# Routing of two mixture-of-experts layers in smaller groups: part of the second mixture's choice and scatters moved into the loop of 32 heads, the first mixture's choice split in two, 16 scatters of the third moved later

**Profile.** The page is one execution under the profiler, slowest core; times in us unless marked ns, Lnnn a source line. Parts: engine busy times, 40 slices in busy tenths (PEclk is TensorE's granted clock), DMA queues, the critical chain, the costliest instruction groups (busy, mean ns, idle before and its releaser), DMA issues. The chain is left out here.

```text
span 1382.2 us, 25401 instructions
## 1 busy us (share of the span) xinstructions
PE 1119.8 (81%) x7220; PEld 812.5 (59%) x7221; DVE 773.1 (56%) x2743; ACT 501.8 (36%) x1333; POOL 564.0 (41%) x852
## 2 busy tenths in 40 slices
PE   5467999999999946999967799858987865799960
PEld 4355877777777733666645576524554533588850
DVE  5758373124444435877537454474777743755546
ACT  0245311123333312666631144312765532144430
POOL 4561037603333335655405344420221556455540
PEclk9998699999999977999977999955999976899985
DMA  9689943213333353110001244351000112356647
GB/s 407 166 276 282 340 152 110 102 45 106 106 108 108 108 230 131 48 62 17 2 0 71 87 129 135 107 214 71 2 2 2 48 64 80 98 160 163 163 146 254
DMA packets 92377, 169.37 MB, mean 123 GB/s; under 512 B 11287, under 2 KB 70825, under 8 KB 91305
## 3 DMA queue, kind: packets, MB, share of 16 engines
q1 hardware_dynamic: 72585, 107.63, 25.6%
q0 software_dynamic: 17664, 48.91, 9.8%
q10 hardware_dynamic: 2043, 11.75, 2.1%
HBM read 82.64 MB, written 85.61 MB: 122 GB/s over the span
## 5 line engine op out<-in xcount | busy, mean ns | idle before, releaser
L1957 PE MATMUL bank<-weights,xT 128*128 x832 | 239.8, 411 | 0.5 <-ACT xT L2036 0.4
L1811 POOL DMA_INDIRECT slots_out<-weights,y_rows x128 | 122.6, 958 | 137.6 <-DVE y_rows L2175 93.5
L1805 POOL DMA_INDIRECT slots_in<-xn_wide,row_in x112 | 110.1, 983 | 117.1 <-DVE xn_wide L1638 83.9
L1957 PEld LDWEIGHTS bank<-weights,xT 128*128 128x128 f32 x832 | 141.9, 190 | 24.8 <-issue 1.2
L1811 POOL DMA_INDIRECT slots_out<-pack,y_rows x80 | 76.5, 957 | 149.8 <-DVE y_rows L2175 142.4
L2036 ACT COPY xT<-bank 128x256 f32<-128x256 f32 x208 | 77.4, 372 | 115.8 <-PE bank L1949 115.6
L1318 PE MATMUL bank<-ctx,weights 32*128 32x256 f32 x512 | 84.9, 453 | 39.5 <-DVE weights L1422 25.2
L1422 DVE TENSOR_REDUCE weights<-bank 128x2 f32<-128x512 f32 x128 | 85.7, 684 | 28.7 <-PE bank L1318 28.0
L1908 PE MATMUL bank<-weights,rows 128*128 128x256 f32 x256 | 75.5, 410 | 29.7 <-DVE x L2134 29.7
L1372 ACT ACTIVATE weights<-bank 128x512 f32<-128x512 f32 x128 | 72.6, 596 | 66.5 <-PE bank L1326 66.5
L2152 DVE TENSOR_TENSOR weights<-weights,bank 128x128 f32<-128x128 f32 x128 | 36.8, 288 | 104.6 <-ACT weights L2040 104.6
(11 more groups left out here) (408 smaller groups left out, 2518.2 us busy)
## 6 DMA issues: line engine op xcount, KB each, us to landing
slots_in<-xs_wide SPq DMA_DIRECT2D x16, 2112.0 KB, 18.9
weights<-slots_in SPq DMA_DIRECT2D x96, 132.0 KB, 2.3
xs_wide<-slots_in SPq DMA_DIRECT2D x72, 132.0 KB, 2.2
rows<-slots_out SPq DMA_DIRECT2D x16, 512.0 KB, 3.4
xn_wide<-slots_out SPq DMA_DIRECT2D x16, 512.0 KB, 4.9
weights<-in_l_gu SPq DMA_DIRECT2D x1, 7040.0 KB
pack<-slots_in SPq DMA_DIRECT2D x40, 132.0 KB
weights<-in_l_gu ACTq DMA_DIRECT2D x1, 4608.0 KB, 14.3
```

What stands on the lines that cost most here:

```text
L1805: pool.indirect_dma_start(out=slots_in, in_=xn_wide[:, t, :], in_offset=None, out_offset=bass.IndirectOffsetOnAxis(ap=row_in[:, t, i:i + 1 ...
L1811: pool.indirect_dma_start(out=slots_out, in_=y[:, n % U, :], in_offset=None, out_offset=bass.IndirectOffsetOnAxis(ap=y_rows[:, n % U:n % U ...
L1957: last = nc.tensor.matmul(out, xT[:, n.c % 2, c, :], flat(gu_w[:, ds(e, 1), c, :]), start=(c == 0), stop=(c == C - 1 and layer != 2))
```

**Timings so far.**

| | before |
|---|---|
| time, median of 3 (range) | 1382.97 us (1382.49 to 1383.73) |
| profiled execution: time, span | 1384.09 us, 1382.2 us |
| busy in the span: TensorE, VectorE, ScalarE, GpSimd | 1119.8, 773.1, 501.8, 564.0 us |
| first mixture: first router transpose, last shared matmul ends | 137.6, 295.1 us |
| loop of 32 heads, 640 to 660 us: TensorE, VectorE, GpSimd busy | 19.76, 14.54, 11.54 of 20 us |
| loop of 32 heads, 660 to 680 us: TensorE, VectorE, GpSimd busy | 19.76, 10.28, 10.34 of 20 us |
| second mixture: first shared transpose, last shared matmul ends | 712.6, 789.4 us |
| second mixture: 32 scatters, first to last start | 735.5 to 775.3 us |
| third mixture: first shared transpose, last shared matmul ends | 1156.7, 1203.1 us |
| granted TensorE clock, 700 to 760 us | 0.57, 0.80, 0.77 by 20 us |

**Task.**

```python
x = x + tanh(g_xattn[2]) * L2_xattn(layernorm(x), ctx, Wq, Wk, Wv)      # 32 heads of 8 features
x = x + tanh(g_ffn[2])   * L2_ffn(layernorm(x), ...)                    # second mixture, top 2

# second mixture
aff = sigmoid(x @ wa)
topk_p, topk_i = top_k(aff, 2);  topk_p = topk_p / topk_p.sum(-1)
routed = einsum(experts_all(x), combine(topk_p, topk_i))
return x + shared(x) + routed
# first mixture: softmax, top 4; shared expert of 704 hidden features behind a sigmoid gate
# third mixture: sigmoid + bias, best 2 of 4 groups, top 4
```

**Patch.** Five parts:

- **Second mixture.** The choice, the counts and the places of batches 0 to 6 are made inside the loop of the 32 heads, and 14 of the 32 scatters are issued there (2, 4, 4, 4 in iterations 13 to 16). The sigmoid's exponential is taken as each logit is copied. The loop's block no longer drains GpSimd at its end. After the loop, 9 batches are left to choose and 18 scatters to issue.
- **First mixture.** Logits of batches 0 to 7 come first, then the shared expert begins; the logits of 8 to 15 go one by one into its first 8 chunks. Choice and placing run for two groups of 8 batches, counted at chunks 5 and 14 (before: all at chunk 6).
- **Third mixture.** The loop before it issues 32 instead of 48 scatters (the last six iterations 6, 6, 6, 6, 4, 4 instead of 6, 6, 6, 10, 10, 10); the mixture begins with the other 16.
- **PSUM of the shared expert's result**, all mixtures: two banks in turn instead of three.
- **Order on VectorE**, all mixtures: `shared_add` of chunk n-3 now stands ahead of `shared_hidden` of chunk n.

```diff
@@ many_heads @@
-            block = st.enter_context(nc.Block())
+            n_counts = NE * MIDDLE                       # MIDDLE = 7
+            count_in = MIDDLE + 4
+            scatter_in = {count_in + 2: 2, count_in + 3: 4, count_in + 4: 4, count_in + 5: 4}
+            block = st.enter_context(nc.Block(no_gpsimd_drain=True))
...
+                    for t, i in itertools.islice(sent, scatter_in.get(b, 0)):
+                        scatter(t, i)
...
+                    if b == count_in:
+                        chosen = rt["sel"][:, 0:MIDDLE]
+                        pe.wait_ge(tri_ready, 2)
+                        pe.wait_ge(sel_ready, 1)
+                        nc.tensor.matmul(T[:, D + NE:D + NE + n_counts], rt["before"], flat(chosen), start=True,
+                                         stop=True)
+                        nc.tensor.matmul(T[:, D + NE + n_counts:D + NE + 2 * n_counts].rearrange(
+                            "p (e t) -> p e t", e=NE), ones[:], chosen.rearrange("p t e -> p e t"), start=True, stop=True)
...
-                        nc.scalar.copy(second_logits[:, b - 3, :], T[:, D:D + NE]).then_inc(l_ready, 1)
+                        nc.scalar.activation(second_logits[:, b - 3, :], T[:, D:D + NE], ACT.Exp, scale=-1.0
+                                             ).then_inc(l_ready, 1)
...
+                def choosing():
+                    dve.wait_ge(l_ready, MIDDLE)
+                    yield from sigmoid_scores(route_step, rt, 0, MIDDLE)
+                    yield from choose(2, dve, route_step, rt, 0, MIDDLE, sel_ready)
+
+                def placing():
+                    dve.wait_ge(l_ready, count_in - 2)
+                    nc.vector.tensor_copy(counts, T[:, D + NE:D + NE + 2 * n_counts]).then_inc(cnt_copied, 1)
+                    yield from place_tokens(2, dve, route_step, rt, 0, MIDDLE, (cnt_copied, 1), ..., placed)
+                    yield from share_out(2, route_step, rt, 0, MIDDLE)
+                def route(b):                            # called up to five times in an iteration
+                    if count_in - 2 < b <= count_in:
+                        next(choice, None)
+                    if b > count_in:
+                        next(placement, None)
@@ channel_heads @@
-            scatter_in = {13: 6, 14: 6, 15: 6, 16: 10, 17: 10, 18: 10}
+            scatter_in = {13: 6, 14: 6, 15: 6, 16: 6, 17: 4, 18: 4}
@@ new @@
+    def sigmoid_scores(step, rt, t0, t1):
+        lg = rt["lg"][:, t0:t1]
+        step(nc.vector.tensor_scalar(lg, lg, 1.0, None, ALU.add))
+        step(nc.vector.reciprocal(rt["prob"][:, t0:t1, 0:NE], lg))
+        yield
@@ mixture @@
-            s_GU, s_XT, s_Y = bank[0:3], bank[7], bank[4:7]
-            count_at, pace = {1: (6, 2), 2: (2, 5), 3: (2, 4)}[layer]
+            s_GU, s_XT, s_Y = bank[0:3], bank[7], bank[4:6]
+            groups, starts, count_at, pace = {1: (((0, 8), (8, NB)), (0, 10), (5, 14), 2),
+                                              2: (((t0, NB),), (0,), (2,), 5), 3: (((t0, NB),), (0,), (2,), 4)}[layer]
...
-                for t in range(t0, NB):
+                for t in range(t0 - late // k, NB):
+                    if t in [g[0] for g in groups]:
+                        pool.wait_ge(placed, 2 * [g[0] for g in groups].index(t) + 2)
...
-                    for b in range(-1, NB):
-                        if b + 1 < NB:
+                    for b in range(-1, ahead):           # ahead = 8
+                        if b + 1 < ahead:
...
-                        if i == 0 and t >= 3:
-                            pe.wait_ge(sh_added, t - 2)
+                        if i == 0 and t >= 2:
+                            pe.wait_ge(sh_added, t - 1)
...
+                    if not fronted and n < NB - ahead:
+                        route_turn(ahead + n)
+                    if n in count_at:
+                        count(count_at.index(n))
                     if n >= 2:
                         shared_down(n - 2)
+                    if not fronted and n < NB - ahead:
+                        logits(ahead + n)
...
+                    if not fronted and n < NB - ahead:   # ScalarE
+                        front_copy(ahead + n)
+                    if not fronted and n == starts[1] - 1:
+                        exps(1)
...
                 for n in range(len(chunks) + 3):         # VectorE
-                    if n < len(chunks):
-                        shared_hidden(n)
                     if n >= 3 and chunks[n - 3][1] == pieces - 1:
                         for u in range(2):
                             shared_add(2 * chunks[n - 3][0] + u)
+                    if not fronted and 1 <= n <= NB - ahead:
+                        take_logits(ahead + n - 1)
+                    if n < len(chunks):
+                        shared_hidden(n)
@@ callers @@
-            many_heads()
-            mixture(2, *routing_views(2), 0, nc.alloc_semaphore("scattered2"))
+            many_heads(rt["tiles"], scattered)
+            mixture(2, rt, carve, MIDDLE, scattered)
...
-            mixture(3, rt, carve, LAST, scattered)
+            mixture(3, rt, carve, LAST, scattered, 16)
```

More of the change, by code:

```diff
@@ L181, in _build @@
     FIRST, LAST = 7, 12
+    MIDDLE = 7
     ctxT_loaded, pack_loaded, late_loaded, rest_loaded = (
@@ L234, in carver, with pack_span @@
         return carve
+    def pack_span(first, last):
+        names = [k for k, _ in PACKED]
+        begin, end = (sum(n for _, n in PACKED[:names.index(k) + i]) for i, k in enumerate((first, last)))
+        return pack[:, begin:end]
     def finish_vector(dve, own, var_ready, rstd_ready):
@@ L721, in _build, with many_heads @@
     second_logits = small["l0_gamma"].rearrange("p (t e) -> p t e", t=NB)
-    def many_heads():
+    def many_heads(tiles, scattered):
         H, HD, G, W, N = 32, 8, 4, 32, 8
@@ L754, in many_heads @@
             router = small["l2_router"]
-            block = st.enter_context(nc.Block())
+            spare = pack_span("l0_beta", "l0_bout")
+            spare2 = pack_span("l0_scale", "l0_bias")
+            per_token = lambda a: a.rearrange("p (t e) -> p t e", t=NB)
+            rt = dict(rep=per_token(spare[:, 0:NB * PAD]), row=spare[:, NB * PAD:(PAD + 2) * NB].rearrange(
+                "p (i t) -> p i t", i=2), prob=per_token(spare2[:, 0:NB * PAD]), before=spare2[:, NB * PAD:NB * PAD + P],
+                sel=carve([P, NB, NE]), acc=carve([P, NE * MIDDLE]), go_on=carve([P, NE * MIDDLE]), tiles=tiles,
+                lg=second_logits)
+            n_counts = NE * MIDDLE
+            counts = spare[:, 0:2 * n_counts]
+            count_in = MIDDLE + 4
+            scatter_in = {count_in + 2: 2, count_in + 3: 4, count_in + 4: 4, count_in + 5: 4}
+            assert sum(scatter_in.values()) == 2 * MIDDLE
+            block = st.enter_context(nc.Block(no_gpsimd_drain=True))
             S, PV, PROJ, T = bank[0:4], bank[4], bank[5:7], bank[7]
@@ L790, in _, with scatter @@
                 pool.wait_ge(mask_ready, 15)
+                make_before(pool, rt, tri_ready)
                 step = Chain(pool, pool_own)
+                def scatter(t, i):
+                    if (t, i) == (0, 0):
+                        pool.wait_ge(placed, 2)
+                    pool.indirect_dma_start(out=slots_in, in_=xn_wide[:, t, :], in_offset=None,
+                                            out_offset=bass.IndirectOffsetOnAxis(ap=row_in[:, t, i:i + 1], axis=0)
+                                            ).then_inc(scattered, 16)
+                sent = itertools.product(range(MIDDLE), range(2))
                 def rstds(b):
@@ L1070, in finish @@
                                                    ALU.add).then_inc(added, 1)
+                route_step = Chain(dve, route_own)
+                def choosing():
[5 more added lines that the diff above has]
+                    nc.vector.tensor_copy(counts, T[:, D + NE:D + NE + 2 * n_counts]).then_inc(cnt_copied, 1)
+                    yield from place_tokens(2, dve, route_step, rt, 0, MIDDLE, (cnt_copied, 1),
+                                            counts[:, 0:n_counts].rearrange("p (t e) -> p t e", e=NE),
+                                            counts[:, n_counts:2 * n_counts].rearrange("p (e t) -> p e t", e=NE), placed)
+                    yield from share_out(2, route_step, rt, 0, MIDDLE)
+                choice, placement = choosing(), placing()
+                def route(b):
[3 more added lines that the diff above has]
+                        next(placement, None)
                 for b in iterations:
+                    if b == count_in + 1:
+                        route(b)
                     if there(b + 1):
                         scale(b + 1)
+                    route(b)
                     if there(b + 5):
@@ L1082, in _ @@
                         spread(b + 1)
+                    route(b)
+                    if b == count_in:
+                        for _ in choice:
+                            pass
```

(126 more changed lines are left out.)

62 lines of the change are left out of this document (27 added, 35 removed).

**Forecast.** TensorE's waits were taken to bound the first two mixtures and the heads' loop, GpSimd's last roots the third's start. Minus 12, minus 17, minus 7 and plus 2 made minus 34, shaded to minus 33: 1350 us, range 1340 to 1363.

**Outcome.** Change in run time: -1.7%.

The changed kernel took 1359.91 us (median of 4, 1358.05 to 1361.14) against 1383.35 us: ratio 0.9826, 95% interval 0.9809 to 0.9844. That is 23.4 us less, where 33 were forecast; the time lies in the range.

What follows compares the result with a forecast made beforehand.

Steps and rivals of the forecast that it cites:

- The third mixture (forecast minus 12): Loop before it: with six and four scatters ahead of GpSimd's last two roots, the mixture begins 12 us earlier; late scatters fit.
- The first mixture (forecast minus 7: Eight router steps leave the start (9.4 us), costing 6.5 as fillers and 2 of waits; additions' 6.2 us vanish: minus 7.
- The second mixture (forecast minus 15: TensorE's waits, 13.6 us for additions and 3.6 for the choice: 15 of these 17 us counted as saved.
- So two banks suffice: Shared expert's result, second mixture: VectorE's new order does additions during the next gate-up product, so two banks are enough.
- Heads' loop (forecast plus 2: TensorE bounds the loop, VectorE and GpSimd have over a quarter free; two count products and some delays: plus 2 us.
- minus 2 for the drain: End of the heads' loop without the drain: 2 us saved, counted within the second mixture's minus 17.
- The rival in the prediction: Choice and scatters stall heads' loop (9 + 17.5 us), two banks cost about 12; near 1390 us; slower given 0.05.

**Why the prediction was right in direction and 10 us too low.**

**Main cause of the gain.** Two small edits give as much as the whole change. Putting the additions to x ahead of the next chunk's product on VectorE, alone in the kernel before, took the ratio to 0.9877 (17 us); leaving 32 instead of 48 of the third mixture's scatters in the loop before it, alone, to 0.993 (9.7 us); both together to 0.9802 (0.9778 to 0.9826), where the whole change reached 0.9826 (0.9809 to 0.9844).

The other parts of the change are not without effect; in the traces they cancel. Against the kernel with the two edits alone, the changed kernel is 4.8 us shorter in the heads' loop and the second mixture's shared expert (213.1 to 209.8 and 69.7 to 68.2 us) and 5.3 us longer in the second routed phase and in the third mixture (102.2 to 103.8, 48.8 to 50.7 and 137.2 to 139.0 us), most of which the two banks below explain.

**The third mixture (forecast minus 12).** The forecast said that GpSimd computes the last two inverse roots of the norm behind ten scatters each and that the router's last logits wait for them. That was right: with only these scatters moved, the roots came 5.7 and 13.3 us earlier and the loop took 221.6 instead of 234.6 us. Some 2 us came back in the mixture that follows, where TensorE stayed at its lower level for longer (granted clock over the first 10 us 0.50, before 0.73): 9.7 us were left. In the whole change the loop gave 11.7 us, and the mixture behind it took 5.1 us more.

**The first mixture (forecast minus 7, measured 7.5).** The forecast had 6.2 us from the additions and about 1 us from the eight router steps put between the chunks. The new order alone gave 7.7 us, and with the choice in one group again the time did not change (0.9824 against 0.9826): the 9.4 us that leave the start are paid back.

**The second mixture (forecast minus 15, measured 10.2 in the shared expert).** This term was mis-sized. The forecast let nearly all of the 13.6 us of waits for additions vanish. Four waits of 1.57 us in the steady pairs did (6.3 us). The two early ones did not. TensorE's timeline, first the kernel before, then the changed one:

```profile
738.89 1.22 PE L1908 MATMUL bank<-weights,rows 128*128 128x256 f32 x2 [2.33 <-DVE x L2134]
...
750.77 1.22 PE L1908 MATMUL bank<-weights,rows 128*128 128x256 f32 x2 [4.29 <-DVE x L2134]
```

```profile
725.07 2.04 PE L1999 MATMUL bank<-weights,rows 128*128 128x256 f32 x4 [3.54 <-DVE x L2249]
...
737.74 2.04 PE L1999 MATMUL bank<-weights,rows 128*128 128x256 f32 x4 [5.00 <-DVE x L2249]
```

The additions there stand behind the steps that list the tiles and weigh the rows, in either order: in the changed kernel VectorE was busy with them, and one hidden product between, from 726.1 to 736.6 us, and the addition for which TensorE waited began at 737.1. The banks are not the reason, since with the new order alone, and three banks, 8.5 us of waits stayed. The last wait, 0.7 us at the end, became 1.2 with two banks.

**"So two banks suffice" was the step that failed.** It was read from the steady pairs, and there it holds. At the end of the second and third shared expert, where no gate-up product is left to cover an addition, the last pairs wait for each other, and TensorE then runs the start of the routed tiles in part at its lower level (granted clock over the first 10 us 0.83 and 0.72 to 0.77 in the three traces with two banks, 1.00 in the five with three). With three banks again in the second and third mixture the kernel took 1350.68 us, ratio 0.9761 (0.9747 to 0.9774), 9 us less than the change, which is the size of the shortfall. About 6 of them can be placed in the traces: 1.1 us in the second mixture's shared expert, 1.6 in its routed phase, about 1.5 at the third's end (14.2 to 12.6 us from its last gate-up product to its first routed transpose), 1.8 in its routed phase. The rest lies where the two programs are alike, in the first mixture and at the third's start, by where the clock rose; why all five executions with three banks had it (1349.05 to 1351.46 us, against 1358.05 to 1361.14) is not shown.

That this kernel ends at the forecast is partly luck: its second shared expert is 11.3 us shorter than before, not 15, and the first and the third mixture with its loop give 9.4 and 14.1 us, not 7 and 12. It is also 8.6 us faster than the two small edits alone, 4.8 us of it in the heads' loop and the second shared expert: with three banks the rest of the change is worth some microseconds, which two banks hid.

**Heads' loop (forecast plus 2, and minus 2 for the drain).** About right: the loop went from 211.5 to 209.8 us. In the four traces with GpSimd's drain TensorE waited 3.7 to 4.8 us at the loop's end, in the four without it 1.0; the drain was not taken out alone. Making the choice and 14 scatters in the loop cost it 1.5 to 3 us and gave the second mixture 1.8 to 2.5 us: with the move taken back the kernel took 1357.53 us, 0.9804 (0.9787 to 0.982), no slower. The scatters that were moved did not set the second mixture's end before: the last started at 775.3 us, and the shared products ended at 789.4.

**The rival in the prediction** said that the choice and the scatters would stall the loop by 9 + 17.5 us and that two banks would make TensorE wait for each addition, at about 12 us. The first did not come. The second did, at the ends of the shared experts only, at 6 to 9 us.

**Clock.** Differences of 1 to 2 us between single traces are not an edit's by themselves. In the first mixture the same code took 151.0 us in one trace and 149.0 and 149.1 in two others; from 10 to 20 us after its start the granted clock was 0.50, 0.69 and 0.65. At the end of the loop before the third mixture the same products ran at 2.08 us in the changed kernel and 1.13 in the kernel with the scatters alone moved, after the same waits:

```profile
1098.25 2.08 PE L1401 MATMUL bank<-weights 32*128 32x256 f32 x8
```

```profile
1117.13 1.13 PE L1326 MATMUL bank<-weights 32*128 32x256 f32 x8
```

The Trainium skill, in "TensorE: Matmul & The Clock Gate", Part 1, says that there are two levels and that it varies from run to run how many products go at the lower one when a kernel starts; these traces agree, here inside a kernel, with 2 us in the first mixture. That the tails of two banks cost the routed phase 1.6 to 2.4 us was seen in three traces of three, and in none of the five with three banks; that it is always so is not shown.

**What to carry to other kernels.**

Before a long chain of work is moved to an earlier loop, ask which wait ends last in the stage that it leaves: here TensorE waited for one small addition that stood behind another engine's result in VectorE's order, and two moved lines gave more than the moved routing. On an in-order engine put what frees a buffer ahead of what waits for a new result, and keep bulk issues such as scatters behind the short steps on which others wait. Check the depth of a ring of buffers at the end of a stage too, not only in its steady part: what it adds there is paid again if TensorE starts the next stage at its lower clock level. When a change has many parts, run the ones that should carry the gain alone: here a part that lost time hid others that gained some.

**What the runs showed of the hardware.**

- A scatter of one batch's rows held GpSimd 0.96 us, and the next began 1.27 us after it. Ordinary operations of GpSimd wait in that row: with ten scatters in front, a root of 0.6 us began 8.7 us after VectorE had its input ready.
- In the changed kernel, with 0.5 us (second mixture) and 0.9 us (third) more of waits at the end of a shared expert than with three banks, TensorE ran the first routed products in part at its lower level (1.74 instead of 1.13 us and 2.07 instead of 1.12 us for the same four). The routed phases took 1.6 to 2.4 us more in all three traces with two banks, though they are the same code.
- In the four traces where the heads' loop ends with a drain of GpSimd, TensorE waited 3.7 to 4.8 us before its next product, and 1.0 us in the four without; at the end of the loop before the third mixture, which has no drain in any kernel, it was 0.95 us.
